# Filler matmuls around a 64-step recurrence: fewer input terms ahead of the candidate product, more dummies at both ends, one weight split moved off GpSimd

### What is the reference?

```python
def step(h, xs):
    xzt, xrt, xht = xs                      # seq @ W_z, seq @ W_r, seq @ W
    z = jax.nn.sigmoid(xzt + h @ U_z + vz)
    r = jax.nn.sigmoid(xrt + h @ U_r + vr)
    hh = jnp.tanh(xht + r * h @ U + vh)
    h_new = (1.0 - z) * h + z * hh
    return (h_new, h_new)
...
Q = jnp.einsum('bsd,dh->bsh', x, W_q)       # K and V alike
scores = jnp.einsum('bqh,bkh->bqk', Q, K) * scale   # causal
out = softmax(scores) @ V @ W_o; x = x + out
...
weights = softmax(einsum('bd,bsd->bs', query, values) / 16, axis=0)
y = values * weights[..., None]
x = x + sum over top-2 experts of router_weight * (y @ W_e.T + b_e)
```

### Which lines change?

Input pieces ahead of the candidate products go from four to one, those behind from five to eight. In the last four steps, one dummy matmul ahead of the candidate products and four behind. The dummies at the start go from 4 to 8 and from 3 to 7. The projection weights are loaded ahead of the third input group, and split by ScalarE (after step 2) and VectorE (after step 3) instead of GpSimd; GpSimd's three clears move ahead of its first input split.

```diff
@@ -46,7 +46,9 @@
 STATE_BITS = 6
 MASKED = -1.0e30
 FILL = 9
-FILL_FRONT = 4
+FILL_FRONT = 1
+BUSY_FRONT = 1
+BUSY_BEHIND = 4
 
 
 def adaln_attn_ffn_kernel(nc, xT_in, x_in, condT_in, w_in, u_in, c_in, gate_bias_in, wqvk_in, wo_in,
@@ -348,6 +350,8 @@
                 cols = slice(gate * D, (gate + 1) * D)
                 sp.dma_start(u[:, :, cols], u_in.rearrange(kview, p=P)[:, :, cols]).then_inc(s_u, 16)
 
+            sp.dma_start(wqvk[:], wqvk_in.rearrange(kview, p=P)).then_inc(s_wqvk, 16)
+
             def load_x(g):
 
                 if g == 2:
@@ -365,7 +369,6 @@
             load_x(2)
             load_x(3)
             load_expert_weights(0)
-            sp.dma_start(wqvk[:], wqvk_in.rearrange(kview, p=P)).then_inc(s_wqvk, 16)
             for half in range(2):
                 sp.dma_start(wo[half * HD:(half + 1) * HD, :], wo_in).then_inc(s_attw, 16)
             sp.dma_start(rq[:, :, 0:E], wrT_in.rearrange(kview, p=P)).then_inc(s_attw, 16)
@@ -437,18 +440,13 @@
             pool.affine_select(out=mask[:, 0:T], in_=mask[:, 0:T], compare_op=ALU.is_ge, fill=MASKED,
                                base=T - 1, pattern=[[0, T]], channel_multiplier=-1).then_inc(s_const, 1)
 
+            pool.memset(be_parts[:].bitcast(F32), 0.0).then_inc(s_be_clear, 1)
+            pool.memset(wqvk_hi[:, :, 3 * HD:4 * HD].bitcast(F32), 0.0).then_inc(s_k_clear, 1)
+            pool.memset(wqvk_lo[:, :, 3 * HD:4 * HD].bitcast(F32), 0.0).then_inc(s_k_clear, 1)
+
             pool.wait_ge(s_first_hi, 1)
             pool.tensor_tensor(seq_lo[:, :, 0:GS * B], stage[:, 0, :, 0:GS * B], seq_hi[:, :, 0:GS * B].bitcast(F32),
                                ALU.subtract).then_inc(s_first_split, 1)
-
-            pool.memset(be_parts[:].bitcast(F32), 0.0).then_inc(s_be_clear, 1)
-            pool.memset(wqvk_hi[:, :, 3 * HD:4 * HD].bitcast(F32), 0.0).then_inc(s_k_clear, 1)
-            pool.memset(wqvk_lo[:, :, 3 * HD:4 * HD].bitcast(F32), 0.0).then_inc(s_k_clear, 1)
-            pool.wait_ge(s_wqvk, 16)
-            pool.tensor_copy(wqvk_hi[:, :, 0:3 * HD], wqvk[:]).then_inc(s_wqvk_hi, 1)
-            pool.wait_ge(s_wqvk_hi, 1)
-            pool.tensor_tensor(wqvk_lo[:, :, 0:3 * HD], wqvk[:], wqvk_hi[:, :, 0:3 * HD].bitcast(F32),
-                               ALU.subtract).then_inc(s_wqvk_split, 1)
 
             pool.wait_ge(s_be, 16)
             pool.tensor_copy(be_hi[:].bitcast(F32R), be[:]).then_inc(s_beh, 1)
@@ -607,6 +605,9 @@
                         seed(parity, (i * (2 * GS) + (s + 1)) * KC, (0,))
                     if not (last_round and s == 2 * GS - 1):
                         state_high(i * (2 * GS) + s)
+                    if s == 2 and first_round:
+                        act.wait_ge(s_wqvk, 16)
+                        act.copy(wqvk_hi[:, :, 0:3 * HD], wqvk[:]).then_inc(s_wqvk_hi, 1)
                     if GS <= s < GS + KC:
                         expert_high(i, s - GS)
 
@@ -884,6 +885,10 @@
                         hidden_low(i * 2 + (parity - 1))
                     if s == 2 and first_round:
                         seed(1)
+                    if s == GS - 1 and first_round:
+                        dve.wait_ge(s_wqvk_hi, 1)
+                        dve.tensor_tensor(wqvk_lo[:, :, 0:3 * HD], wqvk[:], wqvk_hi[:, :, 0:3 * HD].bitcast(F32),
+                                          ALU.subtract).then_inc(s_wqvk_split, 1)
                     if s == 2 * GS - 1:
                         expert_low(i)
                     if not (last_round and s == 2 * GS - 1):
@@ -1131,7 +1136,7 @@
             for n in range(2 * (KC + 1)):
                 last = pe.matmul(banks[n][:], zeros[:, 0:P], zeros[:], start=True, stop=True)
             last.then_inc(s_opened, 1)
-            keep_busy(4)
+            keep_busy(8)
 
             pe.wait_ge(s_const, 1)
             pe.wait_ge(s_cond, 16)
@@ -1147,7 +1152,7 @@
                                      start=(k == 0), stop=(k == KC - 1))
             last.then_inc(s_vproj, 1)
             pe.wait_ge(s_z_range, 2)
-            keep_busy(3)
+            keep_busy(7)
 
             RESET_CAND = ((R_GATE, 0), (H_GATE, 0), (R_GATE, 1), (H_GATE, 1))
             UPDATE = ((Z_GATE, 0), (Z_GATE, 1))
@@ -1215,6 +1220,8 @@
                     if begun == 2 and more:
                         pe.wait_ge(s_seed_z, i * 2 + (parity + 2))
                     issue(pieces, FILL_FRONT)
+                    if not more:
+                        keep_busy(BUSY_FRONT)
                     for m in range(KC):
                         for k in range(KC):
                             if m == 0:
@@ -1222,6 +1229,8 @@
                             last = gate_product(H_GATE, parity, sl, m, k, rh[:, k, :])
                         last.then_inc(s_cgate, 1)
                     issue(pieces, FILL - FILL_FRONT + (SPLITS if first and parity == 0 else 0))
+                    if not more:
+                        keep_busy(BUSY_BEHIND)
 
             def first_terms(gate, m, k, w, x):
```

### What does the profiler show before the change?

How to read it: one execution, slowest core, us unless ns; L and a number is a source line. 1 busy time by engine, 2 the same in 40 slices (tenths; PEclk the granted TensorE clock), 3 DMA queues, 4 the chain that set the end, 5 groups by cost and what they waited for, 6 DMA issues and landing times.

```text
span 525.6 us, 11931 instructions
## 1 busy us (share of the span) xinstructions
PE 509.5 (97%) x3738; PEld 444.8 (85%) x3739; DVE 340.4 (65%) x1026; ACT 203.2 (39%) x618; POOL 49.2 (9%) x80
## 2 busy tenths in 40 slices
PE   8999999999999999999999999996999999999997
PEld 5999999999999999998789889765888888888885
DVE  2676565666656666666476776499666667666665
ACT  2556565565565656555344334321111111111110
POOL 3100000000000000000010011134111111111110
PEclk9999999999999999996999999998999999999999
DMA  7281010100100010002000000001000000000000
GB/s 245 73 264 39 22 41 20 30 29 20 40 20 29 10 40 0 22 10 74 8 0 0 0 0 1 1 1 41 32 22 20 20 30 20 20 30 20 20 20 30
DMA packets 18501, 17.93 MB, mean 34 GB/s; under 512 B 2344, under 2 KB 17968, under 8 KB 18480
## 3 DMA queue, kind: packets, MB, share of 16 engines
q1 hardware_dynamic: 18480, 17.66, 10.4%
HBM read 13.33 MB, written 4.19 MB: 33 GB/s over the span
## 4 chain that ended last, share of the span: by engine, by line
PE 87%; DVE 4%; issue 3%; ACT 2%; POOL 2%; DMA 1%; DVEq 1%; ACTq 0%; SPq 0%; POOLq 0%
PE bank L1412 32%; PE bank L1173 20%; PE bank L1169 12%; PE bank L1287 5%; PE bank L1178 5%; PE bank L1360 3%; PE bank L1350 1%; PE bank L1330 1%; POOL xl L467 1%; PE bank L1306 1%; PE bank L1229 1%; PE bank L1146 1%; DMA rows<-in_c 1%; PE bank L1425 1%; PE bank L1341 1%
## 5 line engine op out<-in xcount | busy, mean ns | idle before, releaser
L1412 PE MATMUL bank<-we_hi,xh 128*128 128x512 f32 x256 | 102.9, 402 | 4.4 <-POOL xl L467 4.1
L1412 PE MATMUL bank<-we_lo,xh 128*128 128x512 f32 x256 | 102.1, 399 | 0.0
L1412 PE MATMUL bank<-we_hi,xl 128*128 128x512 f32 x256 | 101.5, 397 | 0.0
L1074 DVE SCALAR_TENSOR_TENSOR acc_b<-bank,coef,acc_b 128x256 f32<-128x256 f32 x120 | 57.0, 478 | 36.5 <-ACT acc_b L659 36.5
L1173 PE MATMUL bank<-hT,u 128*128 (+1 forms) x504 | 72.7, 287 | 0.9 <-DVE hT L872 0.9
L1173 PEld LDWEIGHTS bank<-hT,u 128*128 128x128 f32 x504 | 65.2, 194 | 7.9 <-DVE hT L872 1.6
L1173 PE MATMUL bank<-rh,u 128*128 128x64 f32 x504 | 65.3, 274 | 0.0
L1173 PEld LDWEIGHTS bank<-rh,u 128*128 128x128 f32 x504 | 63.3, 196 | 0.3
L1412 PEld LDWEIGHTS bank<-we_hi,xh 128*128 128x128 f32 x256 | 48.5, 189 | 16.7 <-POOL xl L467 4.5
L659 ACT COPY acc_b<-bank 128x256 f32<-128x256 f32 x32 | 11.7, 373 | 124.6 <-PE bank L1425 124.6
L1412 PEld LDWEIGHTS bank<-we_hi,xl 128*128 128x128 f32 x256 | 48.5, 189 | 11.8
(11 more groups left out here) (177 smaller groups left out, 787.1 us busy)
## 6 DMA issues: line engine op xcount, KB each, us to landing
stage<-in_xT SPq DMA_DIRECT2D x16, 256.0 KB, 2.6
rows<-in_x SPq DMA_DIRECT2D x4, 1024.0 KB, 6.8
out<-acc_a SPq DMA_DIRECT2D x32, 128.0 KB, 1.7
we_stage<-in_weT SPq DMA_DIRECT2D x8, 256.0 KB, 2.9
rows<-in_c SPq DMA_DIRECT2D x1, 768.0 KB, 4.7
u<-in_u SPq DMA_DIRECT2D x3, 256.0 KB, 6.3
rows<-in_w SPq DMA_DIRECT2D x2, 384.0 KB, 6.1
wqvk<-in_wqvk SPq DMA_DIRECT2D x1, 192.0 KB, 4.3
```

What stands on the lines that cost most here:

```text
L1074: dve.scalar_tensor_tensor(odd_sum, pair[:, D:2 * D], coef[:, bass.ds(j * E + 2 * q + 1, 1)], odd_sum, ALU.mult, ALU.add).then_inc(s_pair_ ...
L1412: last = pe.matmul(banks[pair_banks[p][q]][:], x[:, p, k, :], w[:, k, cols], start=(n == 0), stop=(n == KC * SPLITS - 1))
```

### How fast was the old version?

| what | value |
|---|---|
| median of 3 runs | 523.33 us (521.55 to 527.52) |
| profiled execution, its own time and its span | 527.4 us, span 525.6 us |
| busy: TensorE matmul, weight load, VectorE, ScalarE, GpSimd | 97%, 85%, 65%, 39%, 9% |
| steps with filler, first hidden-state product to the last steps | 19.27 to 232.59 us |
| granted TensorE clock, 235 to 240, 240 to 245, 245 to 250 us | 0.86, 0.50, 0.61 |
| granted TensorE clock everywhere else before 270 us | 1.00 |
| first four dummies of line 1127 | start 3.74 us, 1.91 us long |
| next TensorE work, waiting for the transfer of c | starts 6.11 us |
| GpSimd's two operations on the projection weights | 24.74 us (0.57 us), 25.39 us (1.01 us) |

### What was expected?

The prediction took TensorE's own work, 3.23 us a step, as the bound. From 523.3 us, -10 (term order), -1.5 (scan's end), 0 (start) and -0.5 (GpSimd) gave 511 us, range 506 to 518.

### What happened to the run time?

New time over old: 0.9746, so faster.

The kernel after takes 510.28 us (median of 4, 509.8 to 510.76) against 522.44 us (521.38 to 527.52) for the kernel before: ratio 0.9746, 95% interval 0.9701 to 0.9792. Its profiled execution took 510.56 us.

The account below looks back on a forecast made before the run.

Parts of the forecast that it names:

- The order of the terms: Scan loop steps: one input term before the candidate product and eight behind remove 0.2 us in about 52 steps, -10 us.
- wait of about 0.1 us forecast for the reset state: Scan steps: with less cover in front, a wait of about 0.1 us appears in exchange for the 0.25 us wait.
- The lower bound of 3.23 us a step: Scan step: TensorE's own work, 3.48 us less 0.25 us of waiting; the chain without terms, 2.95 us, fits.
- The dummies in the last four steps: Scan's end: dummies hold the clock, saving about 3 us over two steps, but delay four steps by about 0.3 us: -1.5 us.
- The eight dummies more at the start: Start: they delay up to 3 us of work at the lower clock; an earlier clock rise returns about as much: 0.
- GpSimd: Near 25 us: its split no longer slows VectorE, where a product took 1.03 us: -0.5 us.
- The rival's 530 us: Candidate product waits 0.3 us in 56 steps, plus 3 us at the start, after the end's gain; slower by over 1%: 0.03.

### Why was the prediction right, and which of its terms were not?

The main cause of the gain is the order of the input terms around the candidate products. With one term ahead and eight behind instead of four and five, and nothing else of the change, the kernel took 512.37 us against 523.51: 11.1 of the 12 to 13.5 us. More terms behind the candidate products cover the way to the new state. In the old order that way was left short in two ways: in each step a group of eight hidden-state products took 1.09 us where 0.84 is its own work, and the update gate's products were late, most plainly once in four steps, when the low half of the state came late behind a ScalarE split of 0.63 us. With eight behind, neither is on the chain. A loop step went from 3.66 to 3.41 us; of these 0.25 us, 0.1 are left of the first wait, since a new one of 0.1 to 0.17 us for the reset state appears, and the rest comes from the update gate's products. From the first hidden-state products to the last four steps the two profiles show 213.3 and 201.8 us for 59 steps, 0.2 us each. The reverse move bears it out: with six ahead and three behind the kernel took 538.84 us, a step 3.88 us, and tanh and both VectorE operations stood on the chain.

Point by point:

- **The order of the terms, forecast as -10 us at 0.2 us for each of 52 steps: right.** The order alone gave -11.1 us, and there are 59 such steps. The wait of about 0.1 us forecast for the reset state came too: the candidate products take 0.95 to 1.01 us in most steps where 0.84 is their own work.
- **The lower bound of 3.23 us a step** was not reached, and no split tried comes to it. Two ahead and seven behind all but removes the reset wait (0.85 us, in one step of 3.33 us) but leaves the late low half once in four steps, so that the time is 512.91 us, level with one ahead.
- **The dummies in the last four steps, forecast as -1.5 us because they hold the clock: wrong.** The failed step is that holding the clock at the scan's end is a gain of its own. With these dummies alone the kernel took 525.18 us against 523.51: 1.7 us more, ratio to the kernel before 1.0014 (0.9979 to 1.0048). They do hold the clock: granted 1.00 where the kernel before shows 0.50 from 240 to 245 us. Three things stand against the gain. They delay four steps by 0.2 us each (3.16 against 2.95 us; forecast 0.3). The kernel without them often keeps the clock anyway: of six profiled executions without them, two show 1.00 through the whole end of the scan. And in all four executions with them the clock is at its lower level for longer at the begin of the experts (0.59 and 0.72 in two stretches of 5 us, against 0.99 and 0.67 in the kernel before), and the part behind the scan takes 277.9 to 278.3 us, where executions with the shorter low stretch take 277.0 to 277.3.
- **The eight dummies more at the start, forecast as 0 us: right within the noise.** Alone they gave 522.22 us, ratio 0.9962 (0.992 to 1.0004). They raise the clock earlier (1.00 from 10 to 20 us in all four executions with them, while four of six without them are below that, one with 0.74 and 0.91), but with the GpSimd work in its old place TensorE then waited 0.99 us for a VectorE copy. The 4.1 us between the first steps of the two profiles (19.27 and 15.13 us) are not typical: five other executions of the old start had it at 16.11 to 18.23 us.
- **GpSimd, forecast as -0.5 us: mis-sized.** With its clears late and the weight split on GpSimd again, the kernel after takes 511.93 us instead of 509.93: 2.0 us, of which the two profiles show 1.0. The prediction looked at the weight split (0.3 us seen between the two profiles), and passed over the clears, which moved too: beside GpSimd's work at 9.6 to 12 us a VectorE scaling of 0.29 us took 2.12 us in one execution and 0.89 to 1.61 in six others, and the first products waited for the copy behind it. In the profiled execution of the kernel before this did not show: there the scaling began after the clears, and took 0.29 us.
- **The rival's 530 us** (the reset wait shows in full, 0.3 us in 56 steps, and 3 us at the start) does not add up as it is put: 523.3 + 16.8 + 3 - 1.5 is 541.6 us, and about 530 only if the gain of 10 us is kept beside it. The wait that did appear is 0.1 to 0.17 us.

So the sum of 511 us against 510.28 has the main mechanism right, and is as close as it is by luck: the end was 3.2 us too hopeful, and the terms, the start and GpSimd gave 1.1, 1.3 and 1.5 us more than forecast. The parts measured one by one (-11.1, -1.3, +1.7, -2.0) make -12.7 us, against -12.2 for the whole.

The Trainium skill, "SBUF — State Buffer", in the section on who interferes with whom, says that VectorE and GpSimd share one pair of SBUF ports, which one instruction holds to its end while the other waits, and that copies and scalings can take that pair. The trace agrees in kind: the scaling took 2.12 us beside GpSimd's split and clears, and 0.29 us where the clears had run before. It was held for longer than by one instruction: it began 0.26 us after the split (1.27 us) and ended 0.22 us after the clear that followed (0.95 us).

Open: how the 2.0 us of GpSimd's part divide (1.0 us shows ahead of the first projection in the one profile of each, and the rest may be spread of executions; clears and weight split were not moved one by one). Open too is why the low stretch at the experts is longer with the dummies. It does not follow from the held clock alone, since two executions that held the clock without dummies had the short one; and two without dummies that lost the clock at the scan's end had the long one. The new order without the dummies at the scan's end, but with the rest of the change, was not run; by the 1.7 us above it may be the faster kernel.

### What carries over to other kernels?

Where an engine has filler work and a step has several waits, size each wait before placing filler: compare groups of equal instructions that take longer in one place than in another (1.09 against 0.84 us), not busy shares (97% before and after), and follow the chain over several steps, as a wait can come once in four. The reordering here added a wait of 0.1 to 0.17 us, took away more in every step, and was worth 11.1 us, while dummies that hold a clock over 16 us of 523 gained nothing; before adding them, look at several executions to see how often the clock falls, and where it falls next. Where GpSimd works beside VectorE on the critical path, move even its clears into a stretch where VectorE waits.

### What was not expected of the hardware?

- GpSimd's work can hold a small VectorE operation for over 1.8 us (2.12 us instead of 0.29), and a scan product of 0.23 us for 0.7 us. A clear, which has no input in the trace, is enough: beside one of 0.95 us alone the scaling took 0.89 us.
- The clock's low stretches move between executions and kernels: 0.50 at 240 to 245 us in one execution of the old end of the scan, 1.00 there in another with the same instructions at the end. Twenty-five executions of the kernel before on one chip spread by 7.4 us (521.63 to 529.02), four with the new order alone by 0.1 us (512.32 to 512.43).
